# Experts of a perceiver block: single couples become rounds of two, with five projections ahead

## The chip, the cores and the metric

The kernel runs on all eight cores of one Trainium2 chip. Core b computes batch entry b; the cores share weights and exchange nothing. The time of a run is the device time of its slowest core, in microseconds, and the time before is the median of three such runs. One more run was taken with a profile; the trace rows below come from that execution, of core 0 (its slowest) unless a row group names another core.

## What is computed

Two layers of a perceiver. Each has a cross attention of 64 latents to a context of 1024 rows, a self attention of the latents, and a feed-forward stage. The change touches only the last stage, the mixture of experts of layer 1, which sees 64 tokens of 256 features per core:

```
topk_idx, topk_w = _gate(x, gate_w, gate_bias)
g = jnp.einsum('th,eih->eti', x, expert_gate)
u = jnp.einsum('th,eih->eti', x, expert_up)
outs = jnp.einsum('eti,ehi->eth', jax.nn.silu(g) * u, expert_down)
...
final = (gathered * topk_w[:, :, None]).sum(1)
shared = _mlp(residuals, shared_gate, shared_up, shared_down)
return final.reshape(orig_shape) + shared
```

There are 32 experts of 128 hidden features, of which each token uses 8, and a shared expert that has the size of two more. The gate takes the sigmoid of 32 logits, keeps the two best of four groups of experts, then the eight best experts in them, and normalises their weights to a sum of 2.5. All is float32.

## The kernel before

**Couples.** The kernel computes every expert for every token and gives the unused ones weight 0. Two experts make a couple, 17 couples in all (COUPLES, the last one the shared expert). The 64 tokens of a couple's first expert lie on partitions 0 to 63 of a PSUM bank, those of its second expert on 64 to 127, so that one instruction of ScalarE or VectorE serves both.

**One couple's way** through the engines has six steps:
- `project` (TensorE, line 1456): the gate and up projections of both experts, four float32 matmuls with 64 stationary columns and 256 moving ones. Each is recorded as two, so a project has 8 records. The two halves of the array (columns 0 to 63 and 64 to 127) work side by side: the records come in pairs a few ns apart.
- silu (ScalarE, line 1435): of the gate half, out of PSUM into `act`.
- `hide` (VectorE, line 1411): silu times the up half times the routing weight, into `hid`. It frees the PSUM bank.
- `turn` (TensorE, line 1463): a transpose of `hid`, all 128 columns of the array, into a half of psB.
- `copy` (VectorE, line 1417): of the transpose into `hT`.
- `down` (TensorE, line 1470): the down projection of both experts, two matmuls of 64 columns (4 records), summed over all couples in psE.

**Order.** The order on each engine is written out by hand. On TensorE, step j of the loop at lines 1474 to 1480 issues project(j), turn(j-3) and down(j-4); VectorE's loop (lines 1419 to 1423) alternates hide(j) and copy(j-1); ScalarE takes the silus in order. AHEAD = 4 projections have a bank each (`sums`: the two halves of psA, psD and psC); `hid`, `hT` and `turns` have two places each. The waits between engines are counts of semaphores (`projected`, `silued`, `hidden`, `turned`, `copied`, `downed`); `need` puts in a wait for a place to come free.

**Ahead of the couples** TensorE computes the gate's logits into psF (line 1447), ScalarE takes their sigmoid (line 1431, signal `scored`), and VectorE makes the routing weights in some 25 small operations (lines 1376 to 1406). The projections don't need the weights, hide(0) does: TensorE issues project(0) to project(3) and then waits at turn(0). keep_clock at line 1441 fills an earlier wait with idle matmuls.

**Weights** of a couple are one DMA of 768 KB, queued on SyncE long before (lines 1669 to 1673); project waits for its landing. After the last down, `fold_scalar` and `fold_vector` add the two halves of psE to x, and SyncE stores x.

Of the kernel before, what the change touches and what calls it, by code (L numbers as in the profile page):

```python
# [23 lines left out]
P = 128  # L24
CORES, N, S, D = 8, 64, 1024, 256
# [6 lines left out]
HALF = 512  # L32
# [6 lines left out]
COUPLES = EXPERTS // 2 + 1  # L39
# [9 lines left out]
def Names(**named):  # L49
    return type("Names", (), named)()  # L50
# [14 lines left out]
def need(engine, sem, value):  # L65

    if value > 0:
        engine.wait_ge(sem, value)
# [119 lines left out]
def normed_vector(v, chain, k, n, bank):  # L188

    norm_stats(v, chain, n, k.x[:, :])  # L190
    norm_plain(v, chain, n, k.x[:, :], k.y[:, :])
    norm_copy(v, n, bank, k.yT[:, :, :])
# [3 lines left out]
def fold_scalar(a, k, f, bank):  # L196
    a.wait_ge(f.done, f.nth)
    a.activation(k.upper[:, :], bank[N:P, 0:D], ACT.Copy).then_inc(f.lifted, 1)
# [1166 lines left out]

AHEAD = 4


def experts_vector(v, chain, k):
    t = k.e1
    normed_vector(v, chain, k, t.n, k.psC)

    v.wait_ge(t.scored, 1)
    chain(v.tensor_tensor(t.choice[:, :], t.score[:, :], k.table("gbias"), ALU.add))
    for g in range(GROUPS):
        last = v.max(t.best[:, g, :], t.choice[:, g * PER:(g + 1) * PER])
    chain(last)
    chain(v.tensor_tensor(t.gsum[:, :], t.best[:, :, 0], t.best[:, :, 1], ALU.add))  # L1380

    wide = [P, GROUPS, GROUPS]
    other, own = t.gsum[:, None, :].to_broadcast(wide), t.gsum[:, :, None].to_broadcast(wide)
    v.tensor_tensor(t.more[:, :, :], other, own, ALU.is_gt)
    chain(v.tensor_tensor(t.same[:, :, :], other, own, ALU.is_equal))
    chain(v.tensor_tensor(t.same[:, :, :], t.same[:, :, :], k.table("below").rearrange("p (a b) -> p a b", a=GROUPS), ALU.mult))
    chain(v.tensor_tensor(t.more[:, :, :], t.more[:, :, :], t.same[:, :, :], ALU.add))
    chain(v.tensor_reduce(t.rank[:, :], t.more[:, :, :], AX.X, ALU.add))
    chain(v.tensor_scalar(t.gmask[:, :], t.rank[:, :], TOP_GROUPS - 0.5, None, ALU.is_lt))
    grouped = lambda x: x[:, :].rearrange("p (a b) -> p a b", b=PER)  # L1390
    chain(v.tensor_tensor(grouped(t.masked), grouped(t.choice), t.gmask[:, :, None].to_broadcast([P, GROUPS, PER]), ALU.mult))

    chain(v.tensor_scalar(t.masked[:, :], t.masked[:, :], 0.0, None, ALU.add))
    chain(v.max(t.best8[:, :], t.masked[:, :]))
    chain(v.match_replace(out=t.left[:, :], in_to_replace=t.best8[:, :], in_values=t.masked[:, :], imm_value=MASKED))
    chain(v.tensor_scalar(t.left[:, :], t.left[:, :], MASKED / 2, None, ALU.is_lt))
    chain(v.tensor_tensor(t.masked[:, :], t.left[:, :], t.score[:, :], ALU.mult))
    chain(v.tensor_reduce(t.wsum[:, :], t.masked[:, :], AX.X, ALU.add))
    chain(v.tensor_scalar(t.wsum[:, :], t.wsum[:, :], 1e-20, None, ALU.add))
    chain(v.reciprocal(t.wsum[:, :], t.wsum[:, :]))  # L1400

    for h in range(2):
        rows = slice(N * h, N * h + N)
        of = t.masked[rows, :].rearrange("p (j h) -> p j h", h=2)[:, :, h]
        v.tensor_scalar(t.weight[rows, 0:EXPERTS // 2], of, t.wsum[rows, 0:1], ROUTED_SCALING, ALU.mult, ALU.mult)
    chain(v.memset(t.weight[:, EXPERTS // 2:COUPLES], 1.0))

    def hide(j):
        v.wait_ge(t.silued, j + 1)
        need(v, t.turned, j - 1)  # L1410
        v.scalar_tensor_tensor(out=t.hid[j % 2], in0=t.act[j % AHEAD], scalar=t.weight[:, j:j + 1], in1=t.sums[j % AHEAD][:, P:2 * P],
                               op0=ALU.mult, op1=ALU.mult).then_inc(t.hidden, 1)

    def copy(j):
        v.wait_ge(t.turned, j + 1)
        need(v, t.downed, j - 1)
        v.tensor_copy(t.hT[j % 2], t.turns[j % 2][:, 0:P]).then_inc(t.copied, 1)  # L1417

    for j in range(COUPLES + 1):
        if j < COUPLES:  # L1420
            hide(j)
        if j >= 1:
            copy(j - 1)
    fold_vector(v, chain, k, t.fold, k.psE)


def experts_scalar(a, k):
# [4 lines left out]
    for j in range(COUPLES):  # L1432
        a.wait_ge(t.projected, j + 1)
        need(a, t.hidden, j - AHEAD + 1)
        a.activation(t.act[j % AHEAD], t.sums[j % AHEAD][:, 0:P], ACT.Silu).then_inc(t.silued, 1)
    fold_scalar(a, k, t.fold, k.psE)


def experts_tensor(pe, k):
    t = k.e1  # L1440
    keep_clock(pe, k, k.psA[:, HALF:2 * HALF], 11)
    norm_turn(pe, k, t.n, k.y, k.psC)
    pe.wait_ge(t.n.copied, t.n.nth_turned)
    gw = k.table("gw").rearrange("p (k e) -> p k e", k=KD)
    for d in range(KD):
        for h in range(2):
            last = pe.matmul(k.psF[N * h:N * h + N, 0:EXPERTS], k.yT[:, d, :], gw[:, d, :], start=(d == 0), stop=(d == KD - 1))
    last.then_inc(t.gated, 1)

    def project(j):  # L1450
        k.stream.wait(pe, f"e1_{j}")
        need(pe, t.hidden, j - AHEAD + 1)
        w = k.stream.at(f"e1_{j}")[:, 0:4 * D].rearrange("p (h k n) -> p h k n", h=2, k=KD)
        for d in range(KD):
            for h in range(2):
                last = pe.matmul(t.sums[j % AHEAD][N * h:N * h + N, 0:2 * P], k.yT[:, d, :], w[:, h, d, :], start=(d == 0),  # L1456
                                 stop=(d == KD - 1))
        last.then_inc(t.projected, 1)

    def turn(j):  # L1460
        pe.wait_ge(t.hidden, j + 1)
        need(pe, t.copied, j - 1)
        pe.transpose(t.turns[j % 2][:, 0:P], t.hid[j % 2], k.ident[:, :]).then_inc(t.turned, 1)  # L1463

    def down(j):

        pe.wait_ge(t.copied, j + 1)
        w = k.stream.at(f"e1_{j}")[:, 4 * D:6 * D].rearrange("p (h n) -> p h n", h=2)
        for h in range(2):
            last = pe.matmul(k.psE[N * h:N * h + N, 0:D], t.hT[j % 2][:, N * h:N * h + N], w[:, h, :], start=(j == 0),  # L1470
                             stop=(j == COUPLES - 1))
        last.then_inc(t.downed if j < COUPLES - 1 else t.fold.done, 1)

    for j in range(COUPLES + AHEAD):
        if j < COUPLES:
            project(j)
        if AHEAD - 1 <= j < COUPLES + AHEAD - 1:
            turn(j - AHEAD + 1)
        if j >= AHEAD:
            down(j - AHEAD)  # L1480

# [31 lines left out]
def allocate(nc, sc, i):  # L1515
    sb, ps, sem, sems = sc.sb, sc.ps, sc.sem, sc.sems
    k = Names(nc=nc, i=i)
# [30 lines left out]
              for n, u in enumerate("hl"))  # L1548
# [4 lines left out]
    ws = sb("workspace", [P, 8 * S])  # L1553
# [8 lines left out]
                     w=weighing(KT, 0), fold=folding(1), **sems(  # L1562
        "c0", "angles_loaded var_ready std_ready normed wk_hi wk_lo turned gained turned_lo rows_hi rows_lo keys signed sined multiplied "
        "roped scored clipped"))
# [14 lines left out]
    t = k.a0 = Names(n=norm_tensors(sc, "a0_norm", norms, 2, 2), fold=folding(2), **sems(  # L1579
        "a0", "zeroed masks_built lam_in lam_out projected taken turned turned_copied vprojected vtaken keyed scored shifted exped "  # L1580
        "mixed attT_done attT_copied valued gvar_ready gstd_ready gnormed"))
# [14 lines left out]
    t = k.f0 = Names(n=norm_tensors(sc, "f0_norm", norms, 3, 3), fold=folding(3), **sems(  # L1596
        "f0", "gated gate_scaled upped silued hidden turned hT_copied squared square_scaled gelued"))
# [23 lines left out]
    t = k.a1 = Names(n=norm_tensors(sc, "a1_norm", norms, 6, 5), fold=folding(4), **sems(  # L1621
        "a1", "biased kv_projected keyed projected taken value_taken turned turned_copied k_turned k_copied scored shifted exped probs "
        "pT_done pT_copied summed summed_copied"))
# [7 lines left out]

    t = k.e1 = Names(n=norm_tensors(sc, "e1_norm", norms, 7, 6), fold=folding(5), **sems(
        "e1", "gated scored projected silued hidden turned copied downed"))
    t.hid, t.hT = ([ws[:, (2 * b + u) * P:(2 * b + u + 1) * P] for u in range(2)] for b in range(2))
    t.act = [ws[:, (4 + u) * P:(5 + u) * P] for u in range(AHEAD)]
    t.sums = [k.psA[:, 0:HALF], k.psA[:, HALF:2 * HALF], k.psD, k.psC]
    t.turns = [k.psB[:, u * HALF:(u + 1) * HALF] for u in range(2)]
    t.score, t.choice, t.masked, t.left = (sb(f"e1_{u}", [P, EXPERTS]) for u in ("score", "choice", "masked", "left"))
    t.best, t.best8 = sb("e1_best", [P, GROUPS, 8]), sb("e1_best8", [P, 8])
# [18 lines left out]
    h = lambda layer, g, part: (f"f0_h{layer + 1}{2 * g + part}", i.f0_h[layer, g, part])  # L1658
# [156 lines left out]
```

## Time and profile before

| | |
|---|---|
| median of 3 runs | 308.51 us (308.33 to 309.14) |
| the profiled execution, its own time | 308.96 us |
| span of its slowest core (core 0) | 307.2 us |
| spans of the eight cores | 304.2 to 307.2 us |
| TensorE busy, core 0 | 269.8 us (88% of the span) |
| VectorE, ScalarE, GpSimd busy | 175.8, 121.4, 61.0 us |
| chain that ended last | 66% TensorE, 20% VectorE |

The span is that from the first to the last recorded instruction of one core; the run's own time is 1.8 us longer. PE is TensorE's matmul row, PEld its weight loads, DVE VectorE, ACT ScalarE. In a timeline row the first number is the start in us, the second the stretch from the first start to the last end of the merged instructions, and what stands in brackets is the idle time before them with what ended it. Matmuls are pipelined and the ends of their records are modelled, so the distance between two starts tells what a step takes, not the length of one record.

### The profile page before, as it was taken

The numbers are of one execution on the slowest core, as the hardware profiler recorded it, in microseconds if no ns is written. First come the engines' busy times: TensorE is split into PE (matmuls) and PEld (weight loads), VectorE is DVE, ScalarE is ACT, GpSimd is POOL, SyncE is SP. The second block draws the span as 40 slices with busy tenths as digits, with TensorE's granted clock in tenths as the row PEclk, the third lists the DMA queues.
The fourth block names the chain that finished last, engine by engine and source line by source line (L and its number), as shares of the span: only waits on it lengthen the run. The fifth ranks groups of instructions, "written<-read, shape, count | busy, mean of one in ns | idle before, by whom it ended". The sixth has DMA issues, their size and how long they took to land.

```text
span 307.2 us, 4830 instructions; the slowest of 8 cores (304.2 to 307.2 us)
## 1 busy us (share of the span) xinstructions
PE 269.8 (88%) x1908; PEld 214.7 (70%) x1908; DVE 175.8 (57%) x354; ACT 121.4 (40%) x206; POOL 61.0 (20%) x54
## 2 busy tenths in 40 slices
PE   7549999999999999897898879598988898979995
PEld 7536779999998746655565579597977677745552
DVE  4774899877642339552125487988873054473233
ACT  1147123446687537442314303254546222151110
POOL 0061569502242200000320000633330020000000
PEclk9798999999999999999999997999999999997999
DMA  6992579967004996037159699902210299000000
GB/s 144 269 351 109 119 170 325 235 194 225 1 14 170 282 303 235 2 138 209 66 163 274 218 235 322 364 28 103 58 47 0 97 258 364 4 2 0 2 0 10
DMA packets 8935, 46.90 MB, mean 153 GB/s; under 512 B 1488, under 2 KB 1744, under 8 KB 5840
## 3 DMA queue, kind: packets, MB, share of 16 engines
q1 hardware_dynamic: 8912, 46.59, 49.8%
q8 instruction: 15, 0.25, 0.3%
q14 instruction: 8, 0.07, 0.1%
HBM read 42.32 MB, written 0.07 MB: 138 GB/s over the span
## 4 chain that ended last, share of the span: by engine, by line
PE 66%; DVE 20%; issue 5%; DMA 4%; ACT 3%; SPq 1%; DVEq 0%; ACTq 0%
PE psA L1020 5%; DMA slot_a<-in_wk 4%; PE psB L598 4%; DVE workspace L1102 3%; PE psE L1470 3%; PE psA L1214 3%; PE psB L1214 3%; PE psA L74 3%; PE psE L83 3%; PE psA L1456 2%; PE psF L76 2%; PE psF L74 2%; PE psF L75 2%; PE psE L92 2%; PE psB L74 2%
## 5 line engine op out<-in xcount | busy, mean ns | idle before, releaser
L255 POOL TENSOR_TENSOR pl<-workspace,ph 128x1152 fp32r<-128x1152 f32 x6 | 15.9, 2656 | 53.6 <-ACT ph L249 53.6
L74 PE MATMUL psE<-ctx_hi,ph 128*128 128x258 f32 x68 | 20.0, 294 | 3.2 <-POOL pl L255 1.7
L74 PE MATMUL psF<-ctx_hi,ph 128*128 128x258 f32 x68 | 20.2, 296 | 0.0
L76 PE MATMUL psE<-ctx_hi,pl 128*128 128x258 f32 x68 | 19.2, 283 | 0.0
L76 PE MATMUL psF<-ctx_hi,pl 128*128 128x258 f32 x68 | 19.2, 283 | 0.0
L75 PE MATMUL psE<-ctx_lo,ph 128*128 128x258 f32 x68 | 19.2, 283 | 0.0
L75 PE MATMUL psF<-ctx_lo,ph 128*128 128x258 f32 x68 | 19.2, 282 | 0.0
L105 PE MATMUL psE<-ident 128*128 128x128 f32 x120 | 17.4, 311 | 1.5 <-POOL ident L370 1.5
L105 PEld LDWEIGHTS psE<-ident 128*128 128x128 f32 x120 | 16.9, 226 | 1.6 <-POOL ident L370 1.5
L242 ACT ACTIVATE turned<-turned 128x1024 f32<-128x1024 f32 x8 | 8.5, 1063 | 22.9 <-DVE turned L458 22.9
L1102 DVE TENSOR_REDUCE workspace<-workspace 128x128 f32<-128x1152 f32 x8 | 17.3, 2180 | 0.1
L74 PE MATMUL psB<-ctxT_hi,wk_hi 128*128 128x512 f32 x36 | 15.1, 420 | 0.8 <-ACT raw L769 0.8
L74 PEld LDWEIGHTS psE<-ctx_hi,ph 128*128 128x128 f32 x68 | 12.9, 189 | 3.6 <-POOL pl L255 1.9
L242 ACT ACTIVATE workspace<-workspace 128x1152 f32<-128x1152 f32 x8 | 9.3, 1157 | 14.5 <-DVE workspace L1119 14.5
L1417 DVE COPY workspace<-psB 128x128 f32<-128x128 f32 x17 | 5.0, 292 | 17.5 <-PE psB L1463 17.5
L105 PEld LDWEIGHTS psA<-ident 128*128 128x128 f32 x118 | 13.7, 192 | 1.6 <-issue 1.5
L105 PE MATMUL psA<-ident 128*128 128x128 f32 x118 | 14.8, 279 | 0.0
L76 PE MATMUL psB<-ctxT_hi,wk_lo 128*128 128x512 f32 x36 | 14.1, 392 | 0.0
L75 PE MATMUL psB<-ctxT_lo,wk_hi 128*128 128x512 f32 x36 | 14.1, 391 | 0.0
L458 DVE TENSOR_SCALAR turned<-psB 128x1024 f32<-128x1024 f32 x8 | 9.8, 1225 | 7.5 <-PE psB L598 7.3
L74 PE MATMUL psA<-ctxT_hi,wk_hi 128*128 128x512 f32 x28 | 12.2, 437 | 1.1 <-DVE workspace L448 0.7
L75 PEld LDWEIGHTS psF<-ctx_lo,ph 128*128 128x128 f32 x68 | 12.9, 190 | 0.0
(418 smaller groups left out, 678.7 us busy)
## 6 DMA issues: line engine op xcount, KB each, us to landing
workspace<-workspace SPq DMA_DIRECT2D x32, 128.0 KB, 2.7
turned_e<-in_e SPq DMA_DIRECT2D x3, 768.0 KB, 10.1
probs_e<-in_e SPq DMA_DIRECT2D x3, 768.0 KB, 9.1
rows_e<-in_e SPq DMA_DIRECT2D x3, 768.0 KB, 13.8
slot_b<-in_f_w SPq DMA_DIRECT2D x2, 1024.0 KB, 8.5
probs_h<-in_f_h SPq DMA_DIRECT2D x2, 1024.0 KB, 8.5
rows_h<-in_f_h SPq DMA_DIRECT2D x2, 1024.0 KB, 13.7
weights_e<-in_e SPq DMA_DIRECT2D x2, 768.0 KB, 14.6
```

Of the source, the lines that this page charges most:

```text
L74: pe.matmul(out, lh, rh, start=start, stop=False)
L75: pe.matmul(out, lh, rl, start=False, stop=False)
L76: return pe.matmul(out, ll, rh, start=False, stop=stop)
L83: last = pe.matmul(to[N * h:N * h + N, 0:width], xT[:, k, :], w[:, k, h * width:(h + 1) * width], start=(k == 0), stop=(k == KD - 1))
L105: pe.matmul(bank[:, 0:P], k.ident[:, :], k.ident[:, :], start=True, stop=True)
L242: a.activation(pr, pr, ACT.Exp).then_inc(w.exped, 1)
L255: engine.tensor_tensor(w.pl[e % 2][:, 0:w.tiles, :], pr, w.ph[e % 2][:, 0:w.tiles, :].bitcast(F32), ALU.subtract).then_inc(w.rested, 1)
L458: v.tensor_scalar(c.pr, k.psB[:, :].rearrange("p (t q) -> p t q", q=P), CLIP, -CLIP, ALU.min, ALU.max).then_inc(c.clipped, 1)
L598: last = pe.matmul(k.psB[:, t * P:(t + 1) * P], c.kc[j % AHEAD0][:, t * P:(t + 1) * P], k.qd[:, j, :], start=True, stop=True)
L1020: last = pe.matmul(t.sums[g][N * h:N * h + N, :], t.hT[layer % 2][:, slice_, :], w[:, s, h * F0_GROUP:(h + 1) * F0_GROUP], start=(slice_ = ...
L1102: v.tensor_reduce(c.top[:, cols], c.pr[j % 2][:, :, cols].rearrange("p k q -> p q k"), AX.X, ALU.max).then_inc(c.topped, 1)
L1214: last = pe.matmul(cross1_score(k, n)[:, u, e * P:(e + 1) * P], keys, k.qd[:, p, :], start=True, stop=True)
```

## The change

Couples are taken in rounds of two (`round_of`). A round on TensorE is two projects, the two downs of the round before, and two turns; on VectorE two hides of the next round and then two copies of this one. AHEAD becomes 5, psF is the fifth bank of `sums` (with a wait for `scored` ahead of project(4), since the gate's logits lie there), and `hid` and `hT` get RING = 4 places.

```diff
@@ -1365,7 +1365,14 @@
 
 
 
-AHEAD = 4
+AHEAD = 5
+RING = 4
+ROUNDS = (COUPLES + 1) // 2
+
+
+def round_of(i):
+
+    return range(2 * i, min(2 * i + 2, COUPLES))
 
 
 def experts_vector(v, chain, k):
@@ -1407,20 +1414,22 @@
 
     def hide(j):
         v.wait_ge(t.silued, j + 1)
-        need(v, t.turned, j - 1)
-        v.scalar_tensor_tensor(out=t.hid[j % 2], in0=t.act[j % AHEAD], scalar=t.weight[:, j:j + 1], in1=t.sums[j % AHEAD][:, P:2 * P],
+        need(v, t.turned, j - RING + 1)
+        v.scalar_tensor_tensor(out=t.hid[j % RING], in0=t.act[j % AHEAD], scalar=t.weight[:, j:j + 1], in1=t.sums[j % AHEAD][:, P:2 * P],
                                op0=ALU.mult, op1=ALU.mult).then_inc(t.hidden, 1)
 
     def copy(j):
         v.wait_ge(t.turned, j + 1)
-        need(v, t.downed, j - 1)
-        v.tensor_copy(t.hT[j % 2], t.turns[j % 2][:, 0:P]).then_inc(t.copied, 1)
-
-    for j in range(COUPLES + 1):
-        if j < COUPLES:
+        need(v, t.downed, j - RING + 1)
+        v.tensor_copy(t.hT[j % RING], t.turns[j % 2][:, 0:P]).then_inc(t.copied, 1)
+
+    for j in round_of(0):
+        hide(j)
+    for i in range(ROUNDS):
+        for j in round_of(i + 1):
             hide(j)
-        if j >= 1:
-            copy(j - 1)
+        for j in round_of(i):
+            copy(j)
     fold_vector(v, chain, k, t.fold, k.psE)
 
 
@@ -1450,6 +1459,8 @@
     def project(j):
         k.stream.wait(pe, f"e1_{j}")
         need(pe, t.hidden, j - AHEAD + 1)
+        if j == AHEAD - 1:
+            pe.wait_ge(t.scored, 1)
         w = k.stream.at(f"e1_{j}")[:, 0:4 * D].rearrange("p (h k n) -> p h k n", h=2, k=KD)
         for d in range(KD):
             for h in range(2):
@@ -1460,24 +1471,27 @@
     def turn(j):
         pe.wait_ge(t.hidden, j + 1)
         need(pe, t.copied, j - 1)
-        pe.transpose(t.turns[j % 2][:, 0:P], t.hid[j % 2], k.ident[:, :]).then_inc(t.turned, 1)
+        pe.transpose(t.turns[j % 2][:, 0:P], t.hid[j % RING], k.ident[:, :]).then_inc(t.turned, 1)
 
     def down(j):
 
         pe.wait_ge(t.copied, j + 1)
         w = k.stream.at(f"e1_{j}")[:, 4 * D:6 * D].rearrange("p (h n) -> p h n", h=2)
         for h in range(2):
-            last = pe.matmul(k.psE[N * h:N * h + N, 0:D], t.hT[j % 2][:, N * h:N * h + N], w[:, h, :], start=(j == 0),
+            last = pe.matmul(k.psE[N * h:N * h + N, 0:D], t.hT[j % RING][:, N * h:N * h + N], w[:, h, :], start=(j == 0),
                              stop=(j == COUPLES - 1))
         last.then_inc(t.downed if j < COUPLES - 1 else t.fold.done, 1)
 
-    for j in range(COUPLES + AHEAD):
-        if j < COUPLES:
+    for j in range(AHEAD - 2):
+        project(j)
+    for i in range(ROUNDS + 1):
+        for j in range(2 * i + AHEAD - 2, min(2 * i + AHEAD, COUPLES)):
             project(j)
-        if AHEAD - 1 <= j < COUPLES + AHEAD - 1:
-            turn(j - AHEAD + 1)
-        if j >= AHEAD:
-            down(j - AHEAD)
+        if i >= 1:
+            for j in round_of(i - 1):
+                down(j)
+        for j in round_of(i):
+            turn(j)
 
 
 
@@ -1631,9 +1645,9 @@
 
     t = k.e1 = Names(n=norm_tensors(sc, "e1_norm", norms, 7, 6), fold=folding(5), **sems(
         "e1", "gated scored projected silued hidden turned copied downed"))
-    t.hid, t.hT = ([ws[:, (2 * b + u) * P:(2 * b + u + 1) * P] for u in range(2)] for b in range(2))
-    t.act = [ws[:, (4 + u) * P:(5 + u) * P] for u in range(AHEAD)]
-    t.sums = [k.psA[:, 0:HALF], k.psA[:, HALF:2 * HALF], k.psD, k.psC]
+    t.hid, t.hT = ([ws[:, (RING * b + u) * P:(RING * b + u + 1) * P] for u in range(RING)] for b in range(2))
+    t.act = [ws[:, (2 * RING + u) * P:(2 * RING + 1 + u) * P] for u in range(AHEAD)]
+    t.sums = [k.psA[:, 0:HALF], k.psA[:, HALF:2 * HALF], k.psD, k.psC, k.psF]
     t.turns = [k.psB[:, u * HALF:(u + 1) * HALF] for u in range(2)]
     t.score, t.choice, t.masked, t.left = (sb(f"e1_{u}", [P, EXPERTS]) for u in ("score", "choice", "masked", "left"))
     t.best, t.best8 = sb("e1_best", [P, GROUPS, 8]), sb("e1_best8", [P, 8])
```

## Rows read from the trace of the kernel before

**Rows 1.** Spans of the cores, with the mean granted clock of TensorE

```profile
core 0: 307.2 us, clock 0.978
...
core 3: 306.6 us, clock 0.972
...
core 4: 306.4 us, clock 0.978
```

**Rows 2.** Core 0: stretch, length, busy PE, PEld, DVE, ACT, POOL; PEclk, DMA, GB/s

```profile
277.00:283.00 6.00, 6.00 (x35) 2.92 (x34) 1.61 (x6) 0.56 (x3) 0.00 (x0) 0.72 0.00 0
```

**Rows 3.** Timeline of core 0, from the first projections to the second turn

```profile
271.38 0.20 ACT L1431 ACTIVATE e_score<-psF 128x32 f32<-128x32 f32 x1 [0.57 <-PE psF L1447]
...
272.92 1.03 PE L1456 MATMUL psD<-turned_e,yT 128*64 128x256 f32 x8
...
273.79 1.03 PE L1456 MATMUL psC<-weights_e,yT 128*64 128x256 f32 x8
...
276.20 0.61 DVE L1411 SCALAR_TENSOR_TENSOR workspace<-workspace,e_weight,psA 128x128 f32<-128x128 f32 x2
...
276.61 0.33 PE L1463 MATMUL psB<-ident,workspace 128*128 128x128 f32 x1 [1.78 <-DVE workspace L1411]
...
276.86 1.08 PE L1456 MATMUL psA<-weights_e,yT 128*64 128x256 f32 x8
...
277.88 0.33 PE L1463 MATMUL psB<-ident,workspace 128*128 128x128 f32 x1
```

**Rows 4.** Timelines of cores 3 and 4: first turn and last down of each

```profile
276.05 0.33 PE L1463 MATMUL psB<-ident,workspace 128*128 128x128 f32 x1 [1.79 <-DVE workspace L1411]
...
302.61 0.62 PE L1470 MATMUL psE<-slot_d,workspace 128*64 128x256 f32 x4
...
277.42 0.33 PE L1463 MATMUL psB<-ident,workspace 128*128 128x128 f32 x1 [1.77 <-DVE workspace L1411]
...
302.42 0.62 PE L1470 MATMUL psE<-slot_d,workspace 128*64 128x256 f32 x4
```

**Rows 5.** Timeline of core 0: turn(3), and one full step from turn(12)

```profile
282.87 0.33 PE L1463 MATMUL psB<-ident,workspace 128*128 128x128 f32 x1
...
298.21 0.33 PE L1463 MATMUL psB<-ident,workspace 128*128 128x128 f32 x1
...
298.33 0.28 ACT L1435 ACTIVATE workspace<-psC 128x128 f32<-128x128 f32 x1 [1.43 <-PE psC L1456]
...
298.47 0.65 PE L1470 MATMUL psE<-probs_e,workspace 128*64 128x256 f32 x4
...
298.58 0.29 DVE L1417 COPY workspace<-psB 128x128 f32<-128x128 f32 x1 [1.16 <-PE psB L1463]
...
298.79 0.34 DVE L1411 SCALAR_TENSOR_TENSOR workspace<-workspace,e_weight,psD 128x128 f32<-128x128 f32 x1
...
298.95 1.03 PE L1456 MATMUL psA<-slot_d,yT 128*64 128x256 f32 x8
...
299.92 0.33 PE L1463 MATMUL psB<-ident,workspace 128*128 128x128 f32 x1
```

**Rows 6.** Timeline of core 0, steps without a projection and the last down

```profile
300.18 0.65 PE L1470 MATMUL psE<-probs_e,workspace 128*64 128x256 f32 x4
...
300.76 0.33 PE L1463 MATMUL psB<-ident,workspace 128*128 128x128 f32 x1
...
302.44 0.33 PE L1463 MATMUL psB<-ident,workspace 128*128 128x128 f32 x1
...
302.81 0.29 DVE L1417 COPY workspace<-psB 128x128 f32<-128x128 f32 x1 [0.37 <-PE psB L1463]
...
303.19 0.62 PE L1470 MATMUL psE<-slot_d,workspace 128*64 128x256 f32 x4
```

**Rows 7.** Timeline of core 0, four transposes in a row in an earlier stage

```profile
256.39 0.60 PE L98 MATMUL psD<-ident,workspace 128*128 128x128 f32 x4
...
256.83 0.39 PE L105 MATMUL psA<-ident 128*128 128x128 f32 x2
```

## The prediction

> **What bounds the kernel now.** I read the spans first, then the timeline of the experts' stage. The spans show that the run's time is set by a few cores: core 0 needs 307.2 us, core 3 306.6, core 4 306.4 [rows 1]. The profiled run took 308.96 us, 1.8 more than core 0's span and 0.45 more than the median of 308.51.
>
> In the timeline the stage has three parts, each with its own limit.
>
> *Head.* Four projections run back to back, 0.87 us each (272.92 to 273.79), so the fourth is through at about 274.66. Then TensorE sits idle until the routing weights are there: VectorE starts the first hide at 276.20 and turn(0) starts at 276.61, after 1.78 us of idle time by the modelled ends [rows 3]. VectorE's chain ends last here.
>
> *Clock.* On core 0 the granted clock of the stretch from 277 to 283 us is 0.72 on average [rows 2], a mix of the two levels 2.4 and 1.2 GHz; what went ahead of the fall is that idle time. Core 4 had the same idle time and no such loss: from turn(0) to the last down it takes 302.42 - 277.42 = 25.00 us, core 3 302.61 - 276.05 = 26.56 [rows 4], core 0 303.19 - 276.61 = 26.58 [rows 3, 6]. So the fall costs 1.57 us, and it hits some cores only.
>
> *Steady part.* TensorE never idles: from turn(3) at 282.87 to turn(13) at 299.92 are ten couples, 1.705 us each [rows 5]. A step is turn to down 0.26, down to project 0.48, project to turn 0.97 [rows 5]. A project that is followed by another takes only 0.87 [rows 3], so the way into a turn costs 0.10 more. The same shows behind a down: 300.18 to 300.76 is 0.58 to the next turn [rows 6], against 0.48 to the next project. And a down is half a project (0.43), so 0.05 of the 0.48 comes from leaving the turn. Of 1.705 us some 1.30 are the pairs of matmuls, and 0.41 the turn with its two borders: from work on half the array's columns to work on all of them and back. The cover is ample: the silu takes 0.28, a copy 0.29, a hide 0.34 [rows 5].
>
> **The change, part by part.**
>
> *Rounds.* Six rounds are full, with projects 5 to 16 in them. One costs: turn to project 0.26, two projects 2 x 0.87 and 0.05 for the first pair behind the turn, two downs 0.86, the border to the turn 0.10, and turn to turn. The last doesn't occur in this stage; four transposes in a row elsewhere start 0.11 us apart (0.44 for four, [rows 7]). Bounds: 0.11, or 0.26 if a second turn with its own wait stands as alone as a turn before a down. I take 0.11, since both waits are over long before and the row is of the same 128 x 128 operation. The sum is 0.26 + 1.79 + 0.86 + 0.10 + 0.11 = 3.12 us for two couples instead of 3.41: **-0.29 a round, -1.75 for six**; at the other bound +0.90 on that.
>
> The Trainium skill ("TensorEngine Tiling (Array Packing)", Key Properties) says that changing the tiling mode, and not merely the tile, drains TensorE. By it one pays for the change and not for the turn, and two turns in a row share it, which is the sum above. What speaks against that sum is a rival below.
>
> *Head.* project(4) comes ahead of turn(0) and fills 0.87 of the idle time; its new wait for `scored` is over, as the sigmoid runs at 271.38 and project(4) starts at about 274.66 [rows 3]. Nothing waits behind it. turn(1) follows turn(0) as soon as hide(1) is done: both hides end 0.61 after 276.20, turn(0) started 0.07 after its own, so turn(1) comes at 276.88, 0.27 behind turn(0). Before it was 277.88 - 276.61 = 1.27 [rows 3]. **-1.00.** The idle time before turn(0) goes from 1.95 us (274.66 to 276.61) to 1.08.
>
> *Tail.* From turn(13) no project covers the copies. The last step of before shows that bare: turn 302.44, copy 302.81, down 303.19, so 0.75 from turn to down instead of 0.26 [rows 6]. It happens once before, three times after: down(12) starts 0.75 after turn(12), which is 0.64 after turn(13). Two downs then take 0.96 to the next turn (0.43 + 0.43 + 0.10), the second turn 0.11; so 1.71 to turn(15), again 0.64 + 0.96 to turn(16), and 0.75 to down(16): 4.06. Before, turn(13) at 299.92 to the last down at 303.19 took 3.27 [rows 5, 6]. **+0.79.**
>
> *VectorE's new order*: two hides, then two copies. In a full round the first copy begins 0.37 after the start of the first turn [rows 6], the second copy ends some 0.6 later, which is 0.9 after the start of the second turn; the downs come 0.26 + 1.79 = 2.05 after it. So 1.1 us of slack: the cost is nothing, and the cover is the two projects. What stands ahead of these copies in VectorE's queue is the hides, and the later of them needs the silu of the round's first project. A silu starts 0.12 after the turn that follows its project [rows 5], so 1.09 after the project's start; with 0.28 of silu and 0.34 of hide it is through after 1.8 us, and the round's turns come after 2 x 0.87 + 0.05 + 0.86 + 0.10 = 2.75. The wider rings take only waits away. No DMA is moved; the landing waits come up to 1.6 us earlier, and the stretch of rows 2 shows the DMA engines at a share of 0.00 already.
>
> *Sum.* Per core at full clock: -1.75 - 1.00 + 0.79 = **-1.96**. *Clock:* with the idle time cut to 1.08 us and matmuls on both sides I expect no fall; bounds are 0 and the full 1.57 a core loses now. I take 0 left over, since 1.95 us of idle time was enough on only some cores. Then core 0 ends at 307.2 - 1.96 - 1.57 = 303.7, core 3 at 306.6 - 3.53 = 303.1, core 4 at 306.4 - 1.96 = 304.4. The slowest becomes core 4, and the profiled run 308.96 - (307.2 - 304.4) = 306.2. Against the median the same -2.8 gives 305.7; if its slowest core had no fall, -1.96 gives 306.5; if every late core had one, -3.53 gives 305.0. I forecast **306.0**, with 305.0 to 306.7 as this case's own range.
>
> **Rivals.**
>
> 1. *Each turn pays by itself, grouped or not.* For it: before, every turn of this stage stands alone, so its rows can't tell a cost of the turn from one of the border. Against it: the 0.11 of rows 7, and that the 0.10 appears behind a project and behind a down alike. Then a round stays at 3.41: the full-clock sum is -1.00 + 0.79 = -0.21, core 4 ends at 306.2, and the time is 308.0 by the profiled run, 307.5 by the median. Chance 0.08. The Trainium skill ("TensorE: Matmul & The Clock Gate", Part 3, The mechanism) says that weight loads overlap running matmuls only when the row group differs; all loads here fill 128 rows, so by it every load would stand bare. The trace of before doesn't agree as far as projects go, which follow at 0.87 us for eight records.
>
> 2. *The clock still falls* on some core, at the head or elsewhere. For it: 1.08 us of idle time stay. Then core 0 ends at 303.7 + 1.57 = 305.3, and the time is about 307.0. Chance 0.10.
>
> 3. *Slower: the downs wait for copies in every round.* The place is VectorE's queue, where copies stand behind hides that wait for a silu. It costs from the point where the second copy ends 1.1 us later than the rows say; each us beyond costs six rounds 6 us. With copies 1.8 us late the time would be 306.0 + 6 x 0.7 = 310.2. Against it are the durations of rows 5 and 6. Chance 0.03.
>
> 4. *It does not do what it says*: a wait that I have overlooked keeps project(4) behind turn(0). Then the -1.00 of the head goes and the idle time of 1.95 us stays, with the fall on some cores: 308.96 - 1.75 + 0.79 = 308.0, or 307.6 by the median. For it is only that the order of two engines' waits has many places to be wrong; against it, that project(4) waits for nothing but `scored` and its weights. Chance 0.02.
>
> **How the numbers follow.** My forecast has the chance 0.77. About 0.3% (0.93 us) is what a measurement can tell from no change here, so "faster" is below 307.6. The forecast and the clock rival are faster: 0.77 + 0.10 = 0.87. Rivals 1 and 4 come out about the same: 0.10. Slower is rival 3: 0.03. The range is 305.0 to 307.1: the forecast's own, and upward to the clock rival and to the bound of the second turn (306.0 + 0.90 = 306.9); it leaves out rival 1 and those of no gain or a loss, and what lies under 305.0, together some 0.18.
>
> **What would show it.** Right: round periods of 3.1 us from turn to turn two on; turns 0.11 apart; turn(1) about 0.27 behind turn(0) and one more project ahead of it; no core below the full clock between the first turn and the last down; 0.6 us or so of bare copies three times behind project(16); VectorE idle ahead of its copies, not TensorE ahead of the downs in full rounds. From turn(0) to the last down 23.0 us on every core. Wrong: a period near 3.4 us (rival 1), two core groups 1.6 us apart (rival 2), TensorE idle ahead of downs with projects still to come (rival 3).

## The result, and the profile after

The changed kernel takes 306.60 us (median of 8 runs, 305.66 to 307.89) where the kernel before took 309.17 in the runs beside it. The ratio is 0.9925, with a 95% interval of 0.9901 to 0.9949: faster by 0.75%, or 2.3 us, clear of the 0.3% that count as no change. The forecast was 306.0 us. Here and below a median is that of all runs, while a ratio leaves out runs in a slower state of the chip, such as one of 329.0 us among the eight of the kernel before (without it their median is 309.14).

The spans and clocks of the changed kernel, one profiled execution:

```profile
core 1: 301.7 us, clock 0.993
...
core 5: 304.0 us, clock 0.977
```

The slowest core now ends at 304.0 us, 3.2 before the 307.2 of [rows 1]. The execution's own time is 305.75 us.

The stretch of the experts on core 5, columns as in [rows 2]:

```profile
276.00:300.00 24.00, 22.15 (x181) 12.68 (x181) 9.55 (x37) 3.61 (x13) 0.00 (x0) 1.00 0.00 1
```

The granted clock, third from the end, is 1.00 here and in the same view of the other seven cores; before it was 0.72 on core 0 in the six us from 277, just behind the first turn [rows 2].

The head, in the timeline of core 5:

```profile
274.14 1.03 PE L1467 MATMUL psC<-weights_e,yT 128*64 128x256 f32 x8
...
275.00 1.03 PE L1467 MATMUL psF<-weights_e,yT 128*64 128x256 f32 x8
...
276.54 0.61 DVE L1418 SCALAR_TENSOR_TENSOR workspace<-workspace,e_weight,psA 128x128 f32<-128x128 f32 x2
...
276.94 0.59 PE L1474 MATMUL psB<-ident,workspace 128*128 128x128 f32 x2 [0.91 <-DVE workspace L1418]
...
277.46 1.08 PE L1467 MATMUL psA<-turned,yT 128*64 128x256 f32 x8
```

Set this beside [rows 3]. The new line is the projection into psF at 275.00; the idle time in front of the first turn is down from 1.78 to 0.91 us by the modelled ends, and both turns now stand in one line (x2), with a project 0.52 behind the first. Their records start 0.26 apart; before, the second turn came 1.27 behind the first.

A full round, same timeline:

```profile
283.31 0.44 PE L1474 MATMUL psB<-ident,workspace 128*128 128x128 f32 x2
...
283.68 0.49 DVE L1424 COPY workspace<-psB 128x128 f32<-128x128 f32 x2 [1.32 <-PE psB L1474]
...
283.68 1.08 PE L1467 MATMUL psF<-raw,yT 128*64 128x256 f32 x8
...
284.38 0.79 PEld L1467 LDWEIGHTS psA<-probs_e,yT 128*64 128x64 f32 x8
...
284.60 1.03 PE L1467 MATMUL psA<-probs_e,yT 128*64 128x256 f32 x8
...
285.12 0.35 DVE L1418 SCALAR_TENSOR_TENSOR workspace<-workspace,e_weight,psF 128x128 f32<-128x128 f32 x1 [0.70 <-ACT workspace L1444]
...
285.46 0.60 PE L1481 MATMUL psE<-weights_e,workspace 128*64 128x256 f32 x4
...
286.42 0.44 PE L1474 MATMUL psB<-ident,workspace 128*128 128x128 f32 x2
```

From turn pair to turn pair (283.31 to 286.42) it is 3.11 us for two couples, against 2 x 1.705 in [rows 5]. TensorE has no idle time in it. The copies start with the first project (283.68) and are done in 0.49, long before the downs at 285.46; the hide that waits for a silu (285.12) comes 1.3 before the next turns.

The tail:

```profile
295.75 0.44 PE L1474 MATMUL psB<-ident,workspace 128*128 128x128 f32 x2
...
296.12 0.49 DVE L1424 COPY workspace<-psB 128x128 f32<-128x128 f32 x2 [1.32 <-PE psB L1474]
...
296.46 0.65 PE L1481 MATMUL psE<-probs_e,workspace 128*64 128x256 f32 x4 [0.28 <-DVE workspace L1424]
...
298.19 1.08 PE L1481 MATMUL psE<-rows_e,workspace 128*64 128x256 f32 x8 [0.27 <-DVE workspace L1424]
...
299.20 0.33 PE L1474 MATMUL psB<-ident,workspace 128*128 128x128 f32 x1
...
299.92 0.65 PE L1481 MATMUL psE<-slot_d,workspace 128*64 128x256 f32 x4 [0.38 <-DVE workspace L1424]
```

Each of the three downs that follow turns directly (296.46, 298.19, 299.92) waits for a copy, 0.27 to 0.38 us of idle time each. From the second turn of the first pair here (0.17 behind 295.75) to the last down it is 4.00 us; before, turn(13) to the last down took 3.27 [rows 5, 6]. From turn(0) to the last down: 299.92 - 276.94 = 22.98 us, and the same within 0.02 on every core.

### The profile page after: what moved, and what is told of

Read it like the earlier page. It is cut to its first block, busy times and chain, and to the rows that moved or that the text cites. A ratio compares the mean times of both kernels' runs of the same rounds, so it can differ in the third digit from the quotient of the medians.

```text
span 304.0 us, 4825 instructions; the slowest of 8 cores (301.7 to 304.0 us)
## 1 busy us (share of the span) xinstructions
PE 267.3 (88%) x1908; PEld 215.8 (71%) x1908; DVE 175.4 (58%) x354; ACT 121.5 (40%) x206; POOL 61.1 (20%) x54
## 4 chain that ended last, share of the span: by engine, by line
PE 64%; DVE 20%; issue 5%; ACT 4%; DMA 4%; POOL 1%; SPq 1%; DVEq 0%; ACTq 0%
PE psA L1020 5%; DMA slot_a<-in_wk 4%; PE psB L598 4%; DVE workspace L1102 3%; PE psA L74 3%; PE psE L1481 3%; PE psE L83 3%; PE psF L76 2%; PE psF L74 2%; PE psF L75 2%; PE psA L76 2%; PE psE L92 2%; PE psA L75 2%; PE psB L74 2%; PE psE L74 2%
## 5 line engine op out<-in xcount | busy, mean ns | idle before, releaser
L74 PE MATMUL psE<-ctx_hi,ph 128*128 128x258 f32 x68 | 20.8, 305 | 4.1 <-POOL pl L255 2.6
L105 PE MATMUL psE<-ident 128*128 128x128 f32 x120 | 18.4, 324 | 1.5 <-POOL ident L370 1.5
L105 PEld LDWEIGHTS psE<-ident 128*128 128x128 f32 x120 | 17.9, 238 | 1.6 <-POOL ident L370 1.5
L255 DVE TENSOR_TENSOR pl<-turned,ph 128x1024 fp32r<-128x1024 f32 x8 | 11.1, 1385 | 4.5 <-ACT ph L249 4.5
L75 PEld LDWEIGHTS psE<-ctx_lo,ph 128*128 128x128 f32 x68 | 13.6, 200 | 0.0
L76 PEld LDWEIGHTS psE<-ctx_hi,pl 128*128 128x128 f32 x68 | 13.5, 198 | 0.0
```

What stands on the lines that cost most here:

```text
L74: pe.matmul(out, lh, rh, start=start, stop=False)
L75: pe.matmul(out, lh, rl, start=False, stop=False)
L76: return pe.matmul(out, ll, rh, start=False, stop=stop)
L105: pe.matmul(bank[:, 0:P], k.ident[:, :], k.ident[:, :], start=True, stop=True)
L255: engine.tensor_tensor(w.pl[e % 2][:, 0:w.tiles, :], pr, w.ph[e % 2][:, 0:w.tiles, :].bitcast(F32), ALU.subtract).then_inc(w.rested, 1)
```

## The experiments

All of them were timed against the kernel before on the same chip. The time of a run is that of its slowest core and scatters by some 2 us, so the ratios have intervals up to 0.6% wide; the stretch from turn(0) to the start of the last down ("the stretch" below) repeats within 0.02 us over the eight cores at full clock, and the verdicts rest on it. It is 25.00 us before and 22.98 after. Stretches and clocks of single stages are known from the one profiled execution of each kernel; of the other runs only each core's span and mean clock are on record.

### The fifth projection alone

```diff
-AHEAD = 4
+AHEAD = 5
+        if j == AHEAD - 1:
+            pe.wait_ge(t.scored, 1)
-    t.sums = [k.psA[:, 0:HALF], k.psA[:, HALF:2 * HALF], k.psD, k.psC]
+    t.sums = [k.psA[:, 0:HALF], k.psA[:, HALF:2 * HALF], k.psD, k.psC, k.psF]
```

> The kernel before with the fifth projection alone: single couples, two places for the gated values. Theory (the border between half-width and full-width work costs TensorE 0.30 us, and rounds halve the number of borders): without rounds the step stays at 1.705 us from turn to turn; the fifth projection only moves 0.87 us of work into the idle time ahead of turn(0), so turn(0) to the start of the last down takes 25.0 - 0.85 = 24.15 us on every core, and no core's clock falls in this stage. Time about 1.0 to 1.6 us under the kernel before. Rival (the fifth projection and the clock carry the change, grouping adds nothing): 23.0 us from turn(0) to the last down, as with the whole change.

Measured: 307.36 us, ratio 0.9928 (0.9907 to 0.9949). Timeline of core 2:

```profile
277.66 0.33 PE L1465 MATMUL psB<-ident,workspace 128*128 128x128 f32 x1 [0.91 <-DVE workspace L1411]
...
278.93 0.33 PE L1465 MATMUL psB<-ident,workspace 128*128 128x128 f32 x1
...
280.64 0.33 PE L1465 MATMUL psB<-ident,workspace 128*128 128x128 f32 x1
...
301.80 0.62 PE L1472 MATMUL psE<-slot_d,workspace 128*64 128x256 f32 x4
```

The second turn is still 1.27 behind the first, the steps are still 1.71, and the stretch is 301.80 - 277.66 = 24.14 us, on all eight cores: the fifth projection is worth 0.86 by itself. The run's time fell by some 2.2 us, more than the 1.0 to 1.6 expected; averaged over all cores of the runs that the ratio counts, the spans fell by 1.5 us (305.8 to 304.3). By its time alone this kernel can't be told from the whole change (0.9928 and 0.9925); by the stretch it can.

### Rounds alone, four ahead

```diff
 (the changed kernel)
-AHEAD = 5
+AHEAD = 4
-        if j == AHEAD - 1:
-            pe.wait_ge(t.scored, 1)
-    t.sums = [k.psA[:, 0:HALF], k.psA[:, HALF:2 * HALF], k.psD, k.psC, k.psF]
+    t.sums = [k.psA[:, 0:HALF], k.psA[:, HALF:2 * HALF], k.psD, k.psC]
```

> The change without the fifth projection: rounds of two and four places, four projections ahead, psF unused. Theory: rounds take 3.11 us with two projects; turn(1) 0.27 behind turn(0); since one project is left for the round after turn(13), its copies are covered, so turn(0) to the last down takes 0.27 + 6 x 3.11 + 4.6 = 23.5 us where the clock holds, 25.1 where it falls; the idle time before turn(0) stays 1.8 us, and some cores' clock falls behind it as before. Time 0.7 to 1.5 us under the kernel before. Rival (grouping adds nothing): 25.0 us where the clock holds.

Measured: 307.54 us, ratio 0.9941 (0.9918 to 0.9963). First turns and last down of core 0, then of core 1:

```profile
276.36 0.59 PE L1472 MATMUL psB<-ident,workspace 128*128 128x128 f32 x2 [1.77 <-DVE workspace L1418]
...
301.49 0.65 PE L1479 MATMUL psE<-slot_d,workspace 128*64 128x256 f32 x4 [0.38 <-DVE workspace L1424]
```

```profile
277.48 0.59 PE L1472 MATMUL psB<-ident,workspace 128*128 128x128 f32 x2 [1.77 <-DVE workspace L1418]
...
300.97 0.65 PE L1479 MATMUL psE<-slot_d,workspace 128*64 128x256 f32 x4 [0.39 <-DVE workspace L1424]
```

The idle time before the turns is 1.77 us on both, as before. Core 1 takes 23.49 us for the stretch, core 0 25.13: the clock fell on core 0, and on two more. The run's time fell by some 1.8 us, a little more than the 0.7 to 1.5 expected. So rounds save 1.51 us without the fifth projection, and the fall stays where the idle time stays. The two parts of the change sum to 0.86 + 1.51 = 2.37 and together give 2.02, since with five ahead one project fewer is left to cover copies at the end.

### The turns of a round apart

```diff
 (the changed kernel)
+        for j in round_of(i)[:1]:
+            turn(j)
         if i >= 1:
             for j in round_of(i - 1):
                 down(j)
-        for j in round_of(i):
+        for j in round_of(i)[1:]:
             turn(j)
```

> The whole change, but on TensorE the two turns of a round stand apart: two projects, a turn, two downs, the other turn. Everything else, the fifth projection, the places and VectorE's order, is as in the change. Theory: twice as many borders, so a round takes 3.41 us instead of 3.11 (+0.30). Behind turn(13) the copies now have more cover, so the tail is shorter (2.7 instead of 4.06), and turn(0) to the last down takes about 0.27 + 6 x 3.41 + 2.7 = 23.4 us. Rival (what rounds gain comes from fewer waits and later copies, not from the borders): a round stays at 3.11, and the whole is 21.6 us.

Measured: 306.52 us, ratio 0.9921 (0.9894 to 0.9947). One round of core 7:

```profile
284.35 0.33 PE L1474 MATMUL psB<-ident,workspace 128*128 128x128 f32 x1
...
284.61 1.08 PE L1467 MATMUL psF<-raw,yT 128*64 128x256 f32 x8
...
286.49 0.33 PE L1474 MATMUL psB<-ident,workspace 128*128 128x128 f32 x1
...
286.75 0.65 PE L1481 MATMUL psE<-weights_e,workspace 128*64 128x256 f32 x4
...
287.76 0.33 PE L1474 MATMUL psB<-ident,workspace 128*128 128x128 f32 x1
```

Same instructions, same count, another order: 284.35 to 287.76 is 3.41 us, the pace of before to the hundredth. The 0.30 us a round belong to the border, and moving one turn away from the other gives them all back. The stretch is 23.38 us on every core and not 1.8 us longer than with the change, because the shorter tail returns 1.4.

### The idle time filled, twice

```diff
 (the kernel before)
             project(j)
+        if j == AHEAD - 1:
+            keep_clock(pe, k, k.psE, 14)
```

> The kernel before with 14 idle 128 x 128 matmuls into psE between project(3) and turn(0), some 1.5 us of the idle time; nothing else. Theory (what lowers the clock in this stage is the idle time ahead of turn(0)): no core's clock falls between the first turn and the last down, and that stretch takes 25.0 us on all eight cores. Time 0 to 0.8 us under the kernel before, since only the slowest core counts. Rival (the fall comes from elsewhere): some cores still take 26.6 us.

Measured: 309.37 us, ratio 1.0013 (0.9995 to 1.0031). Head of core 6:

```profile
276.67 3.39 PE L105 MATMUL psE<-ident 128*128 128x128 f32 x28
...
279.90 0.27 PE L1463 MATMUL psB<-ident,workspace 128*128 128x128 f32 x1
```

No core's clock fell in the stage and the stretch is 24.94 to 24.96 us on all eight, but the filling was sized wrong: the 14 matmuls are 28 records and take 3.2 us, not 1.5, and push the first turn back by 1.38 (6.81 us behind project(0) instead of 5.43). What the clock gave, the delay took back and more: averaged over all cores of the runs that the ratio counts, the spans are 306.5 us and before 305.8. The second attempt has 7 in place of 14:

> The kernel before with 7 idle 128 x 128 float32 matmuls into psE between project(3) and turn(0); at 0.22 us each they cover 1.5 of the 1.94 us of idle time. Theory (the idle time ahead of turn(0) is what lowers the clock in this stage): turn(0) comes 5.43 us after project(0) as in the kernel before, no core's clock falls between the first turn and the last down, and from turn(0) to the start of the last down it is 25.0 us on all eight cores. Time 0.3 to 0.8 us under the kernel before, since a core that lost 1.57 us there is not always the slowest by that much. Rival (the fall comes from elsewhere): some cores still take 26.6 us, and the time stays.

Measured: 308.60 us, ratio 0.998 (0.9966 to 0.9994). Head of core 2, and its last down:

```profile
273.77 1.03 PE L1456 MATMUL psD<-turned_e,yT 128*64 128x256 f32 x8
...
274.63 1.03 PE L1456 MATMUL psC<-weights_e,yT 128*64 128x256 f32 x8
...
275.60 1.83 PE L105 MATMUL psE<-ident 128*128 128x128 f32 x14
...
277.44 0.33 PE L1463 MATMUL psB<-ident,workspace 128*128 128x128 f32 x1
...
302.44 0.62 PE L1470 MATMUL psE<-slot_d,workspace 128*64 128x256 f32 x4
```

The first turn is where it was, 25.00 us from it to the last down, on all eight cores. The idle matmuls change nothing but the idle time, and with it gone the fall is gone. That is worth 0.2%, some 0.6 us of the run's time: much less than the 1.57 that a core loses, since not every core had lost it and another core is then the slowest. The other runs bear it out: the mean span over all cores of the runs that the ratio counts is 305.8 us before and 305.3 here. The difference of 0.5 is what 1.57 us comes to when 5 of 16 cores lose it, as in the profiled executions of the two kernels with the whole idle time (2 of 8 before, 3 of 8 with rounds and four ahead).

The same rows hold a second answer. From project(2) to project(3) it is 0.86 us, from project(3) to the first idle matmul 0.97, as from a project to a turn. The idle matmuls are no transposes, but they use all 128 columns: the 0.10 ahead of a turn is the price of going from half the columns to all of them.

### A spread tail, and more projections ahead

These try to beat the change. The first holds project(16) back by one round and puts the last three turns in one round; the second also takes a sixth projection ahead of turn(0) (the turns of full rounds share one bank, so their copies wait for the last turn of the round, and psB's other bank takes the sixth sums); the third makes rounds of three out of the second, with six places in `hid` and `hT`. The order is a table; its other values are left out here:

```diff
 (the changed kernel; first of the three)
-ROUNDS = (COUPLES + 1) // 2
+EDGES = [0, 2, 4, 6, 8, 10, 12, 14, 17]
+ROUNDS = len(EDGES) - 1
+PROJECTS = [range(a, b) for a, b in zip([0, 5, 7, 9, 11, 13, 15, 16, 17, 17], [5, 7, 9, 11, 13, 15, 16, 17, 17])]
...
-    return range(2 * i, min(2 * i + 2, COUPLES))
+    return range(EDGES[i], EDGES[i + 1]) if i < ROUNDS else range(0)
...
-        for j in range(2 * i + AHEAD - 2, min(2 * i + AHEAD, COUPLES)):
+        for j in PROJECTS[i]:
             project(j)
...
 (second and third)
-    t.sums = [k.psA[:, 0:HALF], k.psA[:, HALF:2 * HALF], k.psD, k.psC, k.psF]
+    t.sums = [k.psA[:, 0:HALF], k.psA[:, HALF:2 * HALF], k.psD, k.psC, k.psF, k.psB[:, HALF:2 * HALF]]
-         need(pe, t.copied, j - 1)
+         need(pe, t.copied, max(a for a in EDGES if a <= j) if j < ALONE else 0)
```

> The change, with project(16) held back by one round so that its 0.87 us cover the copies behind turn(13), and the last three turns in one round (the third into psD). Theory (the tail's loss is copies that no project covers): turn(11) to turn(13) takes 2.25 us instead of 3.11, turn(13) to the last down 3.7 instead of 4.1 to 4.2, and turn(0) to the last down 21.8 us instead of 22.97. Time 1.1 us under the changed kernel. Rival (the tail is bound by matmuls and borders, not by copies): 0.3 us less at most, by the one border saved.

Measured: 306.21 us, ratio 0.9912 (0.9897 to 0.9927). The expectation failed: the stretch is 22.99 us, nothing gained. Core 5:

```profile
295.13 0.44 PE L1476 MATMUL psB<-ident,workspace 128*128 128x128 f32 x2
...
295.50 1.08 PE L1469 MATMUL psA<-slot_d,yT 128*64 128x256 f32 x8
...
296.63 0.28 ACT L1446 ACTIVATE workspace<-psA 128x128 f32<-128x128 f32 x1 [1.97 <-PE psA L1469]
...
296.94 0.35 DVE L1420 SCALAR_TENSOR_TENSOR workspace<-workspace,e_weight,psA 128x128 f32<-128x128 f32 x1 [1.90 <-ACT workspace L1446]
...
297.21 0.48 DVE L1426 COPY workspace<-psB 128x128 f32<-128x128 f32 x2
...
297.55 0.65 PE L1483 MATMUL psE<-probs_e,workspace 128*64 128x256 f32 x4 [0.96 <-DVE workspace L1426]
```

The turns at 295.13 are done, yet their copies start at 297.21. Ahead of them in VectorE's queue stands hide(16) at 296.94, which waits for the silu at 296.63 of the project that was held back to 295.50. This is the third rival of the prediction, made by hand: VectorE takes the hides of the next round ahead of the copies, and that is free only as long as a hide's project runs ahead of the turns whose copies stand behind it. TensorE waits, and turn(13) to turn(14) takes 3.26 us instead of the 2.08 that it takes below, once the wait is gone.

> As the run before, with a sixth projection ahead of turn(0): all turns of the full rounds share one bank, so that the other bank of psB takes the sixth sums, and the last three projects stand in a round each. Theory: project(5) goes into the 1.08 us of idle time left (0.2 remain), turn(0) stays 5.43 us behind project(0), and turn(0) to the last down takes 0.27 + 4 x 3.11 + 2 x 2.25 + 3.7 = 20.9 us. Time 0.9 us under the run before, 2.0 under the changed kernel. Rival (one bank for both turns makes copies wait and downs late): rounds over 3.2 us.

Measured: 306.65 us, ratio 0.9909 (0.9885 to 0.9932); stretch 22.13 us and not 20.9. The sixth projection gives its 0.86 against the run before, full rounds stay at 3.11, and the same wait costs 1.18.

> Six projections ahead and rounds of three couples (the last of two), six places for the gated values. Theory (a border pair costs 0.30 us, shared by three): a round with three projects takes 4.5 to 4.6 us, 1.52 a couple instead of 1.555, and turn(0) to the last down 20.7 to 20.9 us, 0 to 0.2 less than with rounds of two and six ahead. Time the same as that run within what can be measured. Rival (three hides and three copies a round are too long for VectorE, or the silus come late): TensorE waits ahead of turns or downs, rounds over 4.7 us.

Measured: 305.88 us, ratio 0.9909 (0.9881 to 0.9937); stretch 22.10 us and not 20.7 to 20.9. Full rounds of three take 4.52 us as expected; late hides hold up two of the later rounds, by 0.31 and 1.18 us.

The mending takes a hide ahead of the copies only if its project is out by then:

```diff
-    for j in round_of(0):
-        hide(j)
-    for i in range(ROUNDS):
-        for j in round_of(i + 1):
-            hide(j)
+    hides = iter(range(COUPLES))
+    for j in round_of(0):
+        hide(next(hides))
+    for i in range(ROUNDS):
+        while (j := next(hides, COUPLES)) < min(EDGES[min(i + 2, ROUNDS)], PROJECTS[i].stop):
+            hide(j)
+        hides = iter(range(j, COUPLES))
         for j in round_of(i):
             copy(j)
```

> The tail-spread kernel with one thing mended in VectorE's order: a hide whose project comes a round later stands behind the copies of the round and not ahead of them. Theory (in the run before, copy(12) and copy(13) stood behind hide(16), which waited for the silu of the held-back project, 1.18 us): turn(13) to turn(14) goes from 3.26 to 2.08 us, and turn(0) to the last down from 22.99 to 21.8. Time about 1.1 us under the changed kernel. Rival (the wait there was something else, such as the bank of the third turn): 3.26 and 22.99 stay.

Measured: 305.32 us, ratio 0.9885 (0.9862 to 0.9907). Core 4, the same place:

```profile
296.77 0.44 PE L1478 MATMUL psB<-ident,workspace 128*128 128x128 f32 x2
...
297.14 0.49 DVE L1426 COPY workspace<-psB 128x128 f32<-128x128 f32 x2 [0.46 <-PE psB L1478]
...
298.06 0.60 PE L1485 MATMUL psE<-probs_e,workspace 128*64 128x256 f32 x4
...
298.58 0.35 DVE L1420 SCALAR_TENSOR_TENSOR workspace<-workspace,e_weight,psA 128x128 f32<-128x128 f32 x1 [0.95 <-ACT workspace L1448]
...
299.02 0.44 PE L1478 MATMUL psB<-ident,workspace 128*128 128x128 f32 x2
```

Now the copies (297.14) follow the turns, the downs (298.06) don't wait, the hide comes behind at 298.58. The pair of turns at 299.02 is 2.25 after that at 296.77, 0.17 + 2.08, and the stretch is 21.81 us.

> Six projections ahead and the spread tail, with the same mending. Theory: turn(0) to the last down 21.0 us (22.13 - 1.18), 2.0 under the changed kernel. Time about 2 us under the changed kernel. Rival (the copies behind the held-back hide were not the wait): 22.1 stays.

Measured: 304.39 us, ratio 0.9848 (0.9822 to 0.9875); stretch 20.95 us on all cores.

> Six ahead and rounds of three, with the same mending. Theory: full rounds of three stay at 4.52 us, the two with two projects at 3.65, and turn(0) to the last down is 20.6 us instead of 22.10. Time 2.0 to 2.5 us under the changed kernel, and with six ahead in rounds of two within what can be measured. Rival (three of each in VectorE's queue are too long once the late hide is out of the way): TensorE still waits and the whole is over 21.5 us.

Measured: 304.17 us, ratio 0.9847 (0.9818 to 0.9876); stretch 20.60 us on all cores. Timeline of core 2, sixth projection, first turns, last down:

```profile
275.76 1.03 PE L1472 MATMUL psB<-turned,yT 128*64 128x256 f32 x8
...
276.84 0.84 PE L1479 MATMUL psB<-ident,workspace 128*128 128x128 f32 x3
...
297.45 0.60 PE L1486 MATMUL psE<-slot_d,workspace 128*64 128x256 f32 x4
```

Three turns stand in one line (x3), and the sixth projection ends just ahead of them. At 20.95 and 20.60 us, where 21.0 and 20.6 were forecast, the waits behind late hides account for what the first attempts had missed. The last two kernels beat the change by about 0.8%, and the two can't be told apart by their times; by the stretch, rounds of three are 0.35 us shorter than rounds of two.

## Why the prediction held, and where it did not

*What bounds.* Held. The head is bound by VectorE's routing chain (turn(0) stays 5.43 us behind project(0) in every profiled execution but that with 14 idle matmuls, which push it back), the steady part by TensorE, the tail by copies.

*Rounds, -0.29 each.* The size is -0.30: 3.11 us were measured where 3.12 was worked out. Two terms in it were off and cancel. The second turn comes 0.17 behind the first and not 0.11, and the project 0.20 behind the second turn and not 0.26; the sum of 0.37 from the first turn to the project is the one forecast. That these two errors cancel was luck: rows 7, the source of the 0.11, hold no border. From turn(1) to turn(13) it is 22.98 - 0.26 - 4.00 = 18.72 us, 1.74 less than twelve steps of 1.705, where -1.75 was forecast.

That the cost belongs to the border, and the first rival falls, is shown by the turns set apart: 3.41 again with the same instructions. That it belongs to the change of width and not to the transpose as such shows at two places: plain matmuls on all columns have the same 0.10 ahead of them (275.60 with 7 idle matmuls), and the four transposes of [rows 7], which stand among such matmuls, start 0.11 us apart, with the next plain matmul (256.83) 0.11 behind the last. The Trainium skill ("TensorEngine Tiling (Array Packing)", Key Properties) says that a change of tiling mode drains the engine. The trace agrees that the change is what is paid; that a drain is what fills the 0.30 us is not shown. The trace does not agree with what the Trainium skill ("TensorE: Matmul & The Clock Gate", Part 3, The mechanism) says of weight loads, that they overlap running matmuls only when the row group differs: in the full round shown above (core 5) the second project's loads begin at 284.38, while the first project's matmuls are still under way by the modelled ends, and the two projects stay 0.92 apart.

*Head, -1.00.* Held: turn(1) 0.26 behind turn(0), 0.27 forecast, so -1.01. Alone, the fifth projection gives 0.86. The fourth rival fell with it: project(4) runs ahead of turn(0).

*Tail, +0.79.* Held in size: 4.00 from turn(13) to the last down, 4.06 forecast, so +0.73. It is a cost of the five ahead together with the rounds, as the run with four ahead shows. It was avoidable: with project(16) held back and the hides mended, the stretch is 21.81. Rounds, head and tail as measured sum to -2.02 (-1.74 - 1.01 + 0.73), where -1.96 was forecast.

*Clock.* Held: no fall in this stage on any core of the profiled execution, and the experiment with 7 idle matmuls shows that the idle time before turn(0) brings it on. Whether a given core falls was not explained: 5 of 16 did with the whole idle time, none of 88 in the eleven profiled executions with part or all of it filled. The second rival, with 1.08 us of idle time left, did not come.

*VectorE's order costs nothing.* Held for the change. The reason given, that the silu ahead of the later hide is through a good us before the round's turns, is what the failed tail experiment broke.

*The time.* 306.0 was forecast and 306.60 measured. The step that missed is the choice of the reference: 308.51, a median of three runs, was low, and in the larger set of runs beside the changed kernel it is 309.17. The difference was forecast as 2.5 us; the two medians are 2.57 apart, and the ratio makes it 2.3. The sum over single cores was closer, slowest core at 304.4 forecast and 304.0 measured, but that is partly luck: it is core 5 and not core 4, and the cores' starts of the stage differ by up to 2.2 us. Averaged over all cores of the runs that the ratios count, the span went from 305.8 (beside the first four experiments) to 303.3 us: 2.5 less, the 2.0 of the stretch and 0.5 for the clock.

## What to carry to other kernels

Where TensorE alternates between matmuls on half of the array's columns and transposes on all of them, count the borders and not the transposes: two transposes side by side save one border pair, 0.30 us here. Read idle time of TensorE ahead of a long dense stretch as two costs, the time itself and what the clock may lose behind it (here 1.57 us on some cores behind 1.95 us), and fill it with work that has to be done anyway. When the order of one engine is regrouped, walk the queue of the next engine for what now stands ahead of what: a hide that was free in one order cost 1.18 us in another.

## What was not expected

The first of several turns in a row is 0.17 us ahead of the second, the second 0.11 ahead of the third (in rounds of three); so the price of entering seems to show partly behind the first turn, and the price of leaving is by 0.06 smaller than behind a single turn. What sets this was not tried.

The stage repeats to 0.02 us over eight cores, while the run's time scatters by 2.2 us (305.66 to 307.89). In the profiled execution the scatter is made ahead of this stage: the cores start it up to 2.2 us apart (their first turns are at 274.71 to 276.94). It goes with the clock of earlier stages. Core 1, the earliest, has a granted clock under 1.00 in one stretch of ten us only (0.83 from 10 to 20 us); core 5, the latest, in three (0.83, 0.66 and 0.83, from 10 to 30 and from 190 to 200 us). No experiment was made on these falls. Parts of a change of under 1 us could be told apart only by the stage.
